# GpSimd takes the root and the routing weights of the second layer, the feed-forward fillers come in pairs, and the second tile's products of width 1 and its diagonals change places

## The chip, the cores and the metric

The kernel runs on the eight cores of one Trainium2 chip. Two cores share one of the four sequences: each computes 512 output rows of its own and works on a window of 1,024 rows. The cores do not talk to each other. The metric is the device time in microseconds of the slowest core.

Each core has five engines that run their own instruction streams and wait for one another by semaphores: TensorE (PE: matmuls; PEld is its weight load), VectorE (DVE), ScalarE (ACT), GpSimd (POOL) and SyncE (SP, which only starts DMAs here). PSUM has eight banks of 128x512 fp32 that TensorE fills and ScalarE or VectorE empties; GpSimd does not touch them here.

## The reference

Two layers, each on a normalized input. The first adds a linear recurrence with decay (wkv7) and a mixture of 8 experts; the second adds attention over a window of 64 and a mixture of 8 experts with a shared one. Cut to what the change touches:

```python
def step(S, inp):                       # wkv7, one step per token, heads of 64
    rt, dt, kt, vt, at, bt = inp
    sa = jnp.einsum('bhij,bhj->bhi', S, at)
    S = S * dt[:, :, None, :] + sa[..., None] * bt[:, :, None, :] + vt[..., None] * kt[:, :, None, :]
    y = jnp.einsum('bhij,bhj->bhi', S, rt)
    return (S, y)
...
# first layer's experts
w, idx = jax.lax.top_k(xf @ Wr, 2)
w = jax.nn.softmax(w, axis=-1)
y = jnp.einsum('neh,ehc->nec', jax.nn.silu(h) * g, W2)
...
# second layer
xn = _layernorm(x, axis=-1)             # (x - m) / sqrt(v + eps)
x = x + _L1_attn_ref(xn, ...) + _L1_ffn_ref(xn, ...)
# in _L1_ffn_ref
top_k_gates, top_k_idx = jax.lax.top_k(x_flat @ gate_w.T, 2)
top_k_gates = jax.nn.softmax(top_k_gates, axis=1)
gates = gates.at[jnp.arange(T)[:, None], top_k_idx].set(top_k_gates)
h = jnp.einsum('td,ehd->teh', x_flat, experts_w1)
expert_out = jnp.einsum('teh,edh->ted', jax.nn.silu(h), experts_w2)
selected = jnp.einsum('ted,te->td', expert_out, gates)
return (shared + selected).reshape(B, S, D)
```

## The kernel before

**The recurrence as matrices.** The window is cut in 8 chunks of 128 tokens; the recurrence inside a chunk becomes products of 128x128 matrices. Four such matrices for each chunk and head stand in the SBUF array `A` (128 x units x 4 x 128). The decay between two tokens is a product over the way between them, and it is built by levels: at level L (1, 2, 4, ... 64) the kernel multiplies blocks of width L on either side of a boundary, and of the full product only those blocks are kept. Level 0 gives the diagonals. Between two levels the factors `ra`, `bk` and the decays of blocks are multiplied on by one block width; the schedule calls this "grow" (two or three products on GpSimd, one on VectorE, line 1334).

**Tiles and groups.** The chunks are worked in two tiles of four. In the second tile, which the change touches, there are four groups: `c40`, `c41`, `c60`, `c61` (two chunks and one head each). A level of one group is 8 matmuls into one bank; the first pair is `c40` and `c41`, the second `c60` and `c61`.

**Keeping a level.** Step `("lev", L, pair)` fills the banks and `("keep", L, pair)` brings them into `A`. At level 0 ScalarE copies the whole bank (line 1028) and GpSimd clears what lies beyond the diagonal with an affine select (line 845), which computes a position from the partition and a pattern of steps and keeps or replaces the element. Levels 1 to 16 are laid over by VectorE's masked copy (`copy_predicated`, line 1236) with `level_mask`; levels 32 and 64 are copied block by block by ScalarE (line 953).

**The inverse.** While the second tile's levels run, the first tile's matrices are inverted in rounds of doubling width n: step `("inv", 0, n, "V")` (16 matmuls, copied by ScalarE, while VectorE transposes) and `("inv", 0, n, "D")` (16 matmuls, masked copy by VectorE, line 1380).

**Fillers.** Between these steps stand pieces of the first layer's experts: `hid` and `gate` (each three matmuls with 512 columns, of weights that ScalarE rounds, `w_hi`, and of which GpSimd forms the remainder, `w_lo`, line 839), `out`, `hid3`, `gate3`, `out3`. `filler(n)` takes the next n of them.

**What sets the order.** `schedule()` writes one list of steps, and every engine walks this list and issues its own part of each step in that order. `psum_plan` deals out banks in turn, one to eight, in the order in which the steps fill them; so a filler that moves also changes which bank each later product gets. A product waits (`wait_free`) until the one before it in its bank has been taken.

**The second layer.** It interleaves attention (`sc`, `pt`, `av`, `ctx`) with the experts of two halves p of the rows: `h1` (TensorE), a tanh on ScalarE, `hid1` on VectorE (line 1506), `y1` on TensorE, `sum1` on VectorE (line 1525). `f1` is GpSimd's split of an expert's weights (lines 899 and 901). `logit1` finds the two largest of 8 logits, `route1` makes the weights of the routing (ScalarE: exp of the gap; VectorE: lines 1192 to 1208, into `comb`). The second layer's normalization takes its root on ScalarE (line 1085) and its reciprocal on VectorE (line 1163), then VectorE applies it (line 1166).

## Time and profile before

| what | value |
|---|---|
| median of 3 runs | 309.64 us (308.61 to 310.4) |
| the profiled execution's own time | 310.59 us |
| its span on the slowest core | 308.4 us (all cores: 304.0 to 308.4) |
| mean granted TensorE clock, by core | 0.961 to 0.974 |
| TensorE busy | 278.5 us (90%), 2836 matmuls |
| VectorE busy | 182.8 us (59%), 441 instructions |
| ScalarE busy | 136.5 us (44%), 325 instructions |
| GpSimd busy | 128.4 us (42%), 202 instructions |

The span runs from the first to the last instruction of a core; the profiled execution's time is that of the device and includes what lies around the span. Busy TensorE also counts matmuls at the lower clock. The chain of waits of this profile reaches back only some 2 us from the end and is of no use here; the lists of waits and the timelines of the engines are.

### The profile page before, as it was taken

Reading aid. Unit: us, or ns where it says so; the run is one execution under the profiler, and the core shown is the slowest. Engines: PE = TensorE matmul, PEld = TensorE weight load, DVE = VectorE, ACT = ScalarE, POOL = GpSimd, SP = SyncE. Lnnn points to the kernel's source line nnn. Section 1 sums busy time; section 2 is a strip of 40 time slices with the busy share of each in tenths; the row PEclk is TensorE's granted clock in tenths of the full one; section 3 lists DMA queues with packets and bytes.
Section 4 is the critical chain, followed back from the end, with each engine's and each line's share of the span. In section 5 each row is a group of like instructions: output and inputs, shape, how many; then the busy total and the mean of one; then the engine's idle time right before and its main releaser. Section 6 shows DMA issues by size and latency. Waiting matters only on the chain. (4 is left out here: it accounts for less than half of the span.)

```text
span 308.4 us, 7541 instructions; the slowest of 8 cores (304.0 to 308.4 us)
## 1 busy us (share of the span) xinstructions
PE 278.5 (90%) x2836; PEld 228.9 (74%) x2836; DVE 182.8 (59%) x441; ACT 136.5 (44%) x325; POOL 128.4 (42%) x202
## 2 busy tenths in 40 slices
PE   6899899999988688979999997989959979999995
PEld 5434474558866577869888887868858969899994
DVE  4463676677657967623443363755954574667563
ACT  2434826358683211185224131464837442646340
POOL 7339747653747333416830005632312242423320
PEclk9999989999999979989999999899979999999999
DMA  6920000000000000000000005650000000000000
GB/s 157 327 100 0 3 1 0 3 0 3 2 0 2 0 2 3 3 2 3 2 2 2 0 3 192 231 191 2 2 0 4 0 0 2 19 2 3 0 2 17
DMA packets 3074, 9.95 MB, mean 32 GB/s; under 512 B 224, under 2 KB 1760, under 8 KB 2784
## 3 DMA queue, kind: packets, MB, share of 16 engines
q1 hardware_dynamic: 3040, 9.48, 9.4%
q8 instruction: 23, 0.38, 0.5%
q14 instruction: 11, 0.09, 0.1%
HBM read 9.22 MB, written 0.26 MB: 31 GB/s over the span
## 5 line engine op out<-in xcount | busy, mean ns | idle before, releaser
L1556 PE MATMUL bank<-experts,hid 128*128 128x128 f32 (+1 forms) x416 | 53.2, 294 | 6.6 <-DVE hid L1506 3.3
L1556 PEld LDWEIGHTS bank<-experts,hid 128*128 128x128 f32 (+1 forms) x416 | 48.8, 202 | 9.6 <-issue 8.2
L1556 PE MATMUL bank<-x_parts,F_parts 128*128 128x256 f32 (+1 forms) x270 | 52.3, 327 | 0.7 <-POOL F_parts L839 0.7
L1556 PEld LDWEIGHTS bank<-x_parts,F_parts 128*128 128x128 f32 x270 | 37.2, 190 | 6.9 <-issue 4.1
L1138 ACT ACTIVATE act<-bank 128x512 f32<-128x512 f32 x36 | 21.6, 613 | 24.3 <-PE bank L1556 23.9
L1556 PE MATMUL bank<-ra,bk 64*128 64x128 f32 (+1 forms) x292 | 23.0, 296 | 7.1 <-DVE A_layer L1236 4.5
L1556 PEld LDWEIGHTS bank<-ra,bk 64*128 64x128 f32 x292 | 19.9, 200 | 8.8 <-issue 7.4
L1506 DVE SCALAR_TENSOR_TENSOR hid<-act,bank 128x512 f32<-128x512 f32 x36 | 24.3, 680 | 1.9 <-ACT act L1138 1.7
L1124 ACT ACTIVATE bk<-bank,neg_max 128x128 f32<-128x128 f32 x64 | 17.4, 383 | 13.8 <-DVE neg_max L1488 13.8
L899 POOL CAST F_parts<-mix_chain 128x512 fp32r<-128x512 f32 x12 | 7.3, 611 | 37.9 <-issue 35.5
L939 ACT ACTIVATE xd_inv<-bank 128x512 f32<-128x512 f32 (+1 forms) x12 | 7.2, 597 | 33.7 <-PE bank L1556 33.7
L1236 DVE COPY_PREDICATED A_layer<-level_mask,bank 128x512 f32<-128x512 int32 (+1 forms) x28 | 21.6, 842 | 0.0
L939 ACT ACTIVATE mix_chain<-bank 128x128 f32<-128x128 f32 (+1 forms) x25 | 8.1, 341 | 24.4 <-PE bank L1556 24.4
L864 POOL TENSOR_TENSOR ra<-ra,block_decay 128x256 f32<-128x256 f32 x6 | 6.5, 1088 | 27.3 <-PE bank L1556 27.3
L1488 DVE TENSOR_REDUCE neg_max<-bank 128x4 f32<-128x512 f32 x16 | 10.3, 685 | 10.5 <-PE bank L1556 10.5
L1334 DVE TENSOR_TENSOR bk<-bk,block_decay 128x512 f32<-128x512 f32 x12 | 8.9, 741 | 12.1 <-PE bank L1556 12.1
L901 POOL TENSOR_TENSOR F_parts<-mix_chain,F_parts 128x512 fp32r<-128x512 f32 x12 | 15.3, 1278 | 1.0
L899 POOL CAST F_parts<-xd_inv 128x512 fp32r<-128x512 f32 x6 | 3.7, 612 | 27.7 <-issue 27.7
L1525 DVE SCALAR_TENSOR_TENSOR A_layer<-bank,A_layer 128x128 f32<-128x128 f32 x32 | 9.7, 343 | 9.1 <-PE bank L1556 9.1
L1556 PE MATMUL bank<-xd_inv,A_layer 64*64 64x64 f32 x352 | 14.1, 224 | 0.8 <-DVE A_layer L1236 0.5
L1556 PEld LDWEIGHTS bank<-xd_inv,mix_chain 64*64 64x64 f32 x352 | 12.1, 134 | 3.5 <-ACT xd_inv L939 2.4
L1556 PE MATMUL bank<-xd_inv,mix_chain 64*64 64x64 f32 x352 | 13.8, 221 | 0.6 <-ACT xd_inv L939 0.6
(234 smaller groups left out, 584.9 us busy)
## 6 DMA issues: line engine op xcount, KB each, us to landing
experts<-in_W SPq DMA_DIRECT2D x3, 768.0 KB, 13.2
experts<-in_F SPq DMA_DIRECT2D x1, 2304.0 KB, 10.3
mix_chain<-in_F SPq DMA_DIRECT2D x1, 1024.0 KB, 7.6
pack_proj<-in_pack_proj SPq DMA_DIRECT2D x1, 804.0 KB, 9.4
xd_inv<-in_F SPq DMA_DIRECT2D x1, 768.0 KB, 6.8
x_tile<-in_x SPq DMA_DIRECT2D x2, 256.0 KB, 3.7
mix_chain<-in_F SPq DMA_DIRECT2D x1, 512.0 KB, 5.5
pack_mix<-in_pack_mix SPq DMA_DIRECT2D x1, 485.0 KB, 7.2
```

Source lines behind the costliest of these rows:

```text
L864: pool.tensor_tensor(v, v, dv[:, :, 0:1].broadcast_to([P, G, L]), ALU.mult).then_inc(*makes(f"grown{T}"))
L899: pool.tensor_copy(hi, F1_of(n, n + 1)).then_inc(*makes("F1_rounded"))
L901: pool.tensor_tensor(lo, F1_of(n, n + 1), hi, ALU.subtract).then_inc(*makes("F1_split"))
L939: act.activation(dst, src, ACT.Copy).then_inc(*takes(name))
L1124: ins = act.activation(prob[:, n % 2, i, cols(u)], bank(f"sc{n}_{i}")[:, cols(u)], ACT.Exp, bias=neg_max[:, n % 2, i, u:u + 1])
L1138: act.activation(act0[:, i % 3, :], bank(f"h1_{i}")[:], ACT.Tanh, scale=0.5).then_inc(*makes("tanh_done"))
L1236: ins = dve.copy_predicated(dst, mask, src)
L1334: dve.tensor_tensor(v, v, dv[:, :, 1:2].unsqueeze(1).broadcast_to([P, 2, G, L]), ALU.mult).then_inc(*makes(f"grown{T}"))
L1488: dve.tensor_reduce(neg_max[:, n % 2, i, :], bank(f"sc{n}_{i}")[:].rearrange("p (u s) -> p u s", u=QUAD), AX.X, ALU.max, negate=True).then ...
L1506: dve.scalar_tensor_tensor(out=hid1[:, e % 4, 2 * (j % 2):2 * (j % 2) + 2, :].rearrange("p k t -> p (k t)"), in0=act0[:, i % 3, :], scalar ...
L1525: ins = dve.scalar_tensor_tensor(out=acc1[:, b, :], in0=bank(f"y1_{e}")[:, cols(b - b0)], scalar=comb[1][:, b, n - 1:n], in1=acc1[:, b, :] ...
L1556: return pe.matmul(dst, lhsT, rhs, start=start, stop=stop, skip_group_check=onto)
```

## The change

It has four parts.

1. **Fillers in pairs.** When `filler` takes a split `hid` as its last piece, it takes the `gate` behind it as well and owes one piece to the next call. Weights are split three pieces ahead instead of two. The number of pieces asked for after level 4 is 2 instead of 1.
2. **The second tile's levels 1 and 0.** The separate round of level 0 is gone. Level 1 and level 0 of each pair are now multiplied one behind the other. ScalarE copies level 1 into every second column of `A`, GpSimd's affine select keeps in each of those columns the one element that belongs to level 1, and VectorE lays level 0 over with the identity as its mask.
3. **The second root of the second layer's normalization** is a power of -0.5 on GpSimd with one Newton step, and takes the place of ScalarE's root and VectorE's reciprocal.
4. **The second layer's routing weights.** ScalarE takes a tanh of half the gap, and GpSimd forms the two weights, their products with the one-hot rows and the sum. VectorE keeps the comparison that makes the one-hot rows and does it behind the two largest logits.

```diff
-AHEAD = 2
+AHEAD = 3
...
+    owed = 0
+
     def filler(n):
-        taken = []
-        while n:
+        nonlocal owed
+        taken, owed, n = [], max(owed - n, 0), max(n - owed, 0)
+        while n > 0:
             taken.append(fill.pop(0))
             n -= taken[-1][0] not in ("w_hi", "w_lo")
+            if n == 0 and taken[-1][0] == "hid" and taken[-1][1] >= SPLIT_FROM:
+                owed, n = 1, 1
         return taken
...
-    for L, n in zip([0] + LEVELS, [LEVELS[1], None, *LEVELS[2:], None]):
-        s += [("lev", L, one), ("lev", L, two)]
-        if L:
-            s.append(("grow", L, 1))
+    for L, n in zip(LEVELS, [*LEVELS[1:], None]):
+        if L == LEVELS[0]:
+            s += [("lev", 1, one), ("lev", 0, one), ("keep", 1, one), ("lev", 1, two), ("lev", 0, two), ("grow", 1, 1), ("keep", 1, two)]
+        else:
+            s += [("lev", L, one), ("lev", L, two), ("grow", L, 1)]
         s += [("inv", 0, n, "V")] if n else []
-        s.append(("keep", L, one))
-        s += filler(2 if L in LEVELS[:2] else 1) if L < LEVELS[-1] else []
+        s.append(("keep", L if L > 1 else 0, one))
+        s += filler({1: 2, 2: 2, 4: 2}.get(L, 1)) if L < LEVELS[-1] else []
         s += [("inv", 0, n, "D")] if n else []
-        s.append(("keep", L, two))
+        s.append(("keep", L if L > 1 else 0, two))
...
+                if kind == "keep" and arg[0] == 1 and arg[1][0] in TILE_GROUPS[1]:
+
+                    for g in arg[1]:
+                        pool.wait_ge(*is_taken(f"lev1_{g}"))
+                        v = second(A[:, units(g)].rearrange("p u s t -> p (u s) t"), 1)
+                        pool.affine_select(out=v, in_=v, compare_op=ALU.is_equal, fill=0.0, base=0,
+                                           pattern=[[0, v.shape[1]], [-2, HALF], [0, 1]], channel_multiplier=1).then_inc(*makes("diagonal_cut"))
...
+                if kind == "ln1_root" and arg[0] == 1:
+
+                    lo, hi = ENDS[1]
+                    var, r, t = rstd[:, lo:hi], root[:, lo:hi], root_sq[:, lo:hi]
+                    pool.wait_ge(*made("norm_var1", 2))
+                    pool.tensor_tensor(r, var, minus_half[:, lo:hi], ALU.pow).then_inc(*makes("root_step"))
+                    pool.wait_ge(*made("root_step", 1))
+                    pool.tensor_tensor(t, r, r, ALU.mult).then_inc(*makes("root_step"))
+                    pool.wait_ge(*made("root_step", 2))
+                    pool.tensor_tensor(t, t, var, ALU.mult).then_inc(*makes("root_step"))
+                    pool.wait_ge(*made("root_step", 3))
+                    pool.tensor_scalar(t, t, -0.5, 1.5, ALU.mult, ALU.add).then_inc(*makes("root_step"))
+                    pool.wait_ge(*made("root_step", 4))
+                    pool.tensor_tensor(var, r, t, ALU.mult).then_inc(*makes("norm_rstd1"))
+                if kind == "route1":
+
+                    p = arg[0]
+                    b0, b1 = own_chunks(p)
+                    nb, b = b1 - b0, slice(b0, b1)
+                    pool.wait_ge(*made("top_exp1", p + 1))
+                    for j, sign in enumerate((-1.0, 1.0)):
+                        ins = pool.tensor_scalar(top_w[:, j, b], top_exp[:, b], 0.25 * sign, 0.25, ALU.mult, ALU.add)
+                    ins.then_inc(*makes("top_w_step1"))
+                    pool.wait_ge(*made("top_w_step1", p + 1))
+                    pool.wait_ge(*made("hot_ready1", p + 1))
+                    for j in range(2):
+                        ins = pool.tensor_tensor(hot[:, j, b], hot[:, j, b], top_w[:, j, b].unsqueeze(2).broadcast_to([P, nb, NE]), ALU.mult)
+                    ins.then_inc(*makes("hot_step1"))
+                    pool.wait_ge(*made("hot_step1", p + 1))
+                    pool.tensor_tensor(comb[1][:, b], hot[:, 0, b], hot[:, 1, b], ALU.add).then_inc(*makes("comb_ready1"))
...
+                if kind == "keep" and arg[0] == 1 and arg[1][0] in TILE_GROUPS[1]:
+
+                    for g in arg[1]:
+                        act.wait_ge(consts, 1)
+                        act.wait_ge(*is_filled(f"lev1_{g}"))
+                        dst = second(A[:, units(g)].rearrange("p u s t -> p (u s) t"), 1)
+                        n = dst.shape[1]
+                        act.activation(dst, bank(f"lev1_{g}")[:, 0:n * HALF].rearrange("p (s g t) -> p s g t", s=n, t=1), ACT.Copy).then_inc(*takes(f"lev1_{g}"))
...
                     for g in arg[1]:
-                        if 0 < arg[0] < LATE_FROM[g]:
+                        if arg[0] == 0 and g in TILE_GROUPS[1]:
+
+                            dve.wait_ge(*is_filled(f"lev0_{g}"))
+                            dve.wait_ge(*made("diagonal_cut", CUT_ORDER.index(g) + 1))
+                            settle(dve)
+                            dst = A[:, units(g)].rearrange("p u (q s) t -> p (u q) s t", s=2)[:, :, 0, :]
+                            n = dst.shape[1]
+                            dve.copy_predicated(dst, ident[:].bitcast(I32).unsqueeze(1).broadcast_to([P, n, P]),
+                                                bank(f"lev0_{g}")[:, 0:n * P].rearrange("p (s t) -> p s t", s=n)).then_inc(*takes(f"lev0_{g}"))
+                        if g in TILE_GROUPS[0] and 0 < arg[0] < LATE_FROM[g] or 1 < arg[0] < LATE_FROM[g]:
                             early_level(arg[0], g)
```

How the instructions of three engines stand in a row, before and after. First GpSimd at the head of the second tile, before the change. The A_layer rows are the selections, the ra and block_decay rows one "grow", the F_parts rows splits of weights.

```order
L839 TENSOR_TENSOR F_parts<-experts,F_parts 128x128
L845 AFFINE_SELECT A_layer<-A_layer 128x4x128 x2
L839 TENSOR_TENSOR F_parts<-experts,F_parts 128x128
L845 AFFINE_SELECT A_layer<-A_layer 128x4x128 x2
L864 TENSOR_TENSOR ra<-ra,decay 128x256
L866 TENSOR_TENSOR ra<-ra,decay 128x256
L867 TENSOR_TENSOR block_decay<-decay 128x256
```

The same place after the change:

```order
L848 TENSOR_TENSOR F_parts<-experts,F_parts 128x128
L855 AFFINE_SELECT A_layer<-A_layer 128x512 x2
L882 TENSOR_TENSOR ra<-ra,decay 128x256
L884 TENSOR_TENSOR ra<-ra,decay 128x256
L885 TENSOR_TENSOR block_decay<-decay 128x256
L855 AFFINE_SELECT A_layer<-A_layer 128x512 x2
L848 TENSOR_TENSOR F_parts<-experts,F_parts 128x128 x2
```

The first two selections now stand ahead of the grow and the other two behind it, and their tile is every second column of `A`.

Second, TensorE from the turned chunks of the first tile (`ident,bk`) to level 4, before the change. The rows with dx_k and bk are level 0, those with ra and bk the other levels (16 matmuls are both pairs), xd_inv with A_layer is V and xd_inv with mix_chain is D of the inverse, and x_parts with F_parts is a filler (three matmuls) or two (six).

```order
L1732 MATMUL bank<-ident,bk 128x128 x8
L1556 MATMUL bank<-x_parts,F_parts 128x512 x3
L1556 MATMUL bank<-dx_k,bk 128x128 x16
L1556 MATMUL bank<-xd_inv,A_layer 64x64 x16
L1556 MATMUL bank<-x_parts,F_parts 128x512 x3
L1556 MATMUL bank<-xd_inv,mix_chain 64x64 x16
L1556 MATMUL bank<-ra,bk 128x128 x16
L1556 MATMUL bank<-x_parts,F_parts 128x512 x6
L1556 MATMUL bank<-ra,bk 128x128 x16
L1556 MATMUL bank<-xd_inv,A_layer 64x64 x16
L1556 MATMUL bank<-experts,hid 128x128 x8
L1556 MATMUL bank<-x_parts,F_parts 128x512 x3
```

And after it:

```order
L1809 MATMUL bank<-ident,bk 128x128 x8
L1633 MATMUL bank<-x_parts,F_parts 128x512 x6
L1633 MATMUL bank<-ra,bk 128x128 x8
L1633 MATMUL bank<-dx_k,bk 128x128 x8
L1633 MATMUL bank<-ra,bk 128x128 x8
L1633 MATMUL bank<-dx_k,bk 128x128 x8
L1633 MATMUL bank<-xd_inv,A_layer 64x64 x16
L1633 MATMUL bank<-x_parts,F_parts 128x512 x6
L1633 MATMUL bank<-xd_inv,mix_chain 64x64 x16
L1633 MATMUL bank<-ra,bk 128x128 x16
L1633 MATMUL bank<-xd_inv,A_layer 64x64 x16
L1633 MATMUL bank<-experts,hid 128x128 x8
```

Levels 1 and 0 stand together ahead of the inverse's first V, and the filler behind `out` (experts,hid) in the round of level 2 has left it.

Third, VectorE in the first expert half of the second layer, before the change: hid1, the routing (top_sum to the sum of hot), the copies of `pt` (ra), the reduction of `sc` (neg_max), `sum1` (bank,A_layer), the norm (rstd and x_tile,moments,rstd).

```order
L1506 SCALAR_TENSOR_TENSOR hid<-act,bank 128x512
L1192 TENSOR_SCALAR top_sum<-top_exp 128x2
L1194 RECIPROCAL top_w<-top_sum 128x2
L1196 TENSOR_TENSOR top_w<-top_w,top_exp 128x2
L1199 TENSOR_TENSOR hot<-expert_no,top_atf 128x16 x2
L1205 TENSOR_TENSOR hot<-hot,top_w 128x16 x2
L1208 TENSOR_TENSOR A_layer<-hot 128x16
L1498 COPY ra<-bank 128x512 x2
L1506 SCALAR_TENSOR_TENSOR hid<-act,bank 128x512
L1488 TENSOR_REDUCE neg_max<-bank 128x4 x2
L1525 SCALAR_TENSOR_TENSOR A_layer<-bank,A_layer 128x128 x2
L1163 RECIPROCAL rstd<-rstd 128x2
```

And after it:

```order
L1583 SCALAR_TENSOR_TENSOR hid<-act,bank 128x512
L1575 COPY ra<-bank 128x512 x2
L1583 SCALAR_TENSOR_TENSOR hid<-act,bank 128x512
L1565 TENSOR_REDUCE neg_max<-bank 128x4 x2
L1602 SCALAR_TENSOR_TENSOR A_layer<-bank,A_layer 128x128 x2
L1226 TENSOR_SCALAR A_layer<-x_tile,moments,rstd 128x128 x2
```

Eight instructions of the routing and the reciprocal are gone from between hid1 and the norm; the comparison of them now stands behind `logit1`.

## Rows read from the trace of the kernel before

**Rows 1.** TensorE's waits: what it waited for, us in total, times, longest.

```profile
PE bank L1556 <- DVE A_layer L1236: 5.0, 6, 2.7
```

**Rows 2.** Windows: us, busy (x instructions) by engine, granted clock, DMA share, GB/s.

```profile
110.00:112.00 2.00, 2.00 (x22) 1.78 (x19) 0.00 (x0) 0.00 (x0) 0.00 (x0) 0.50 0.00 0
```

**Rows 3.** TensorE's timeline, second tile: start, us, what, idle before and releaser.

```profile
99.48 1.18 PE L1556 MATMUL bank<-ra,bk 64*128 64x128 f32 x16 [0.59 <-DVE A_layer L1236]
...
108.74 3.29 PE L1556 MATMUL bank<-ra,bk 64*128 64x128 f32 x32 [2.65 <-DVE A_layer L1236]
...
123.74 1.15 PE L1556 MATMUL bank<-xd_inv,A_layer 64*64 64x64 f32 x32
124.82 0.96 PE L1556 MATMUL bank<-x_parts,F_parts 128*128 128x512 f32 x3
125.71 1.15 PE L1556 MATMUL bank<-xd_inv,mix_chain 64*64 64x64 f32 x32
```

**Rows 4.** VectorE's timeline, second tile.

```profile
102.00 0.97 DVE L1334 TENSOR_TENSOR bk<-bk,block_decay 128x512 f32<-128x512 f32 x1
...
107.31 2.43 DVE L1236 COPY_PREDICATED A_layer<-level_mask,bank 128x512 f32<-128x512 int32 x2
...
113.56 1.29 DVE L1236 COPY_PREDICATED A_layer<-level_mask,bank 128x512 f32<-128x512 int32 x2
```

**Rows 5.** ScalarE's timeline, head of the second tile.

```profile
91.40 0.60 ACT L939 ACTIVATE xd_inv<-bank 128x512 f32<-128x512 f32 x1
91.89 2.06 ACT L1028 ACTIVATE A_layer<-bank 128x512 f32<-128x512 f32 x4
```

**Rows 6.** GpSimd's timeline: selections at the start and in the second tile.

```profile
3.64 0.65 POOL L755 TENSOR_SCALAR_AFFINE_SELECT level_mask<-level_mask 128x64 f32<-128x64 f32 x1
...
6.12 0.36 POOL L755 TENSOR_SCALAR_AFFINE_SELECT level_mask<-level_mask 128x64 f32<-128x64 f32 x1
...
92.55 1.23 POOL L845 TENSOR_SCALAR_AFFINE_SELECT A_layer<-A_layer 128x512 f32<-128x512 f32 x2 [4.09 <-ACT A_layer L1028]
```

**Rows 7.** GpSimd's timeline: the grow of level 1.

```profile
95.55 0.85 POOL L864 TENSOR_TENSOR ra<-ra,decay 128x256 f32<-128x256 f32 x1 [0.17 <-PE bank L1556]
96.36 1.29 POOL L866 TENSOR_TENSOR ra<-ra,decay 128x256 f32<-128x256 f32 x1
97.61 0.61 POOL L867 TENSOR_TENSOR block_decay<-decay 128x256 f32<-128x256 f32 x1
```

**Rows 8.** VectorE's timeline, first expert half of the second layer.

```profile
216.77 0.16 DVE L1192 TENSOR_SCALAR top_sum<-top_exp 128x2 f32<-128x2 f32 x1
...
217.93 1.25 DVE L1205 TENSOR_TENSOR hot<-hot,top_w 128x16 f32<-128x16 f32 x2
...
219.31 1.28 DVE L1498 COPY ra<-bank 128x512 f32<-128x512 f32 x2
...
223.01 2.08 DVE L1166 TENSOR_SCALAR A_layer<-x_tile,moments,rstd 128x128 f32<-128x128 f32 x2
```

**Rows 9.** TensorE's timeline, experts of the second layer.

```profile
218.91 1.16 PE L1556 MATMUL bank<-dx_k,A_layer 32*128 32x128 f32 x16
...
225.78 3.45 PE L1556 MATMUL bank<-experts,hid 128*128 128x128 f32 x16 [2.86 <-DVE hid L1506]
...
252.64 2.02 PE L1556 MATMUL bank<-experts,hid 128*128 128x128 f32 x16 [1.67 <-issue]
```

**Rows 10.** GpSimd's timeline: small operations, and splits beside the routing and norm.

```profile
150.52 0.20 POOL L780 TENSOR_TENSOR group_head<-every 128x4 f32<-128x4 f32 x1
...
217.79 1.27 POOL L901 TENSOR_TENSOR F_parts<-mix_chain,F_parts 128x512 fp32r<-128x512 f32 x1
...
223.05 0.61 POOL L899 CAST F_parts<-mix_chain 128x512 fp32r<-128x512 f32 x1 [3.98 <-issue]
```

**Rows 11.** VectorE's timeline: the routing of the second half of the rows.

```profile
250.27 0.15 DVE L1192 TENSOR_SCALAR top_sum<-top_exp 128x2 f32<-128x2 f32 x1
...
251.86 1.28 DVE L1506 SCALAR_TENSOR_TENSOR hid<-act,bank 128x512 f32<-128x512 f32 x2
```

45 lines of the change are left out of this document (31 added, 14 removed).

## The prediction

> **What bounds the kernel now.** I first read busy shares: TensorE works 278.5 of 308.4 us, VectorE 182.8, GpSimd 128.4, so only what makes TensorE work longer, slower or stand counts. Then TensorE's list of waits: its largest entry, 5.0 us in six pieces, is for VectorE's masked copies into A (line 1236) [rows 1]. The timeline puts them at the second tile's products (88 to 137 us). The longest stand there, 2.65 us, ends at 108.74, and the 32 matmuls behind it take 3.29 us where 16 took 1.18 at 99.48 [rows 3]: the granted clock of that stretch is 0.50, the lower level, 1.2 GHz [rows 2]. A stand is paid twice. The second long one, 2.86 us, ends at 225.78 and waits for VectorE's hid; again the matmuls behind are slow (3.45 us for 16 that take 2.02 at 252.64) [rows 9].
>
> Below, "products L" are the second tile's matmuls of width L, "first" and "second pair" their two halves of 16 matmuls. A pair fills two PSUM banks, one a group, and at its start waits until both have been taken by their readers.
>
> **The selections.** Before, the order is: copy of the L=0 product by ScalarE, GpSimd's triangular selection over 4 runs of 128 columns, VectorE's masked copy of L=1. After, ScalarE copies L=1, GpSimd keeps one element in each column of that, and VectorE lays L=0 over by a contiguous identity mask. The numbers of elements are the same (128x512 four times on each engine); the shapes are not.
>
> VectorE gains. Its copy of one group costs 1.21 us at widths 1 and 2 (2.43 for two) and 0.65 from width 4 on (1.29 for two) [rows 4]. The identity mask has runs of 128, so I take 0.65: 4 x 0.56 = 2.3 us less. Bounds: nothing (still 1.21) to 2.3.
>
> ScalarE writes every second column instead of whole rows. No row shows such a write; the four copies of 2.06 us [rows 5] are the nearest. I take no change; bounds 0 to +0.5 us each.
>
> GpSimd loses, and this is the term that decides. The selection is told its position by a pattern; the new one has 8 x 64 steps with an innermost length of 1, so 512 runs. The masks made at the start have the same kind of pattern on 64 elements: 64 runs of 1 take 0.65 us, 16 runs of 4 take 0.36 us. That is 0.29 us for 48 runs, 6.0 ns a run. The selection over 4 runs of 128 takes 0.61 us (1.23 for two), which leaves 0.72 ns an element and 0.22 us fixed [rows 6]. The new one: 0.22 + 512 x (6.0 + 0.72) ns = 3.66 us. Bounds: 0.61 (only elements count) to 4.0. I take 3.66: the masks' tile is one evenly stepped run, as the new one is, and still costs by its pattern.
> The Trainium skill (GPSIMD Engine Reference, 7. Performance pitfalls for Q7 kernels) states that reads with a step over 8 bytes cost 2.9 cycles an element rather than 1.9. The new step is just 8 bytes, so the page makes an estimate of 0.8 us a selection, and 306.5 us in all, rival 1; the mask rows speak against it.
>
> **Where it lands.** ScalarE's copies start at 91.89 behind a copy of the inverse's product (91.40) that now comes later [rows 5]; so the first starts at 91.4 and the first selection at 92.0. GpSimd then runs in order: two selections, the three steps of "grow" (0.85 + 1.29 + 0.61 = 2.75 us [rows 7]), two selections. The last bank of L=0 needs the fourth selection and VectorE's copy (0.65), and the second pair of L=2 waits for that bank. It starts at 92.0 + 4c + 2.75 + 0.65 + 0.2 = 95.6 + 4c, c being one selection. With 3.66 that is 110.2, against 99.48 before [rows 3]: **+10.7 us**. The first pair of L=2 needs grow: 92.0 + 2c + 2.1 = 101.4, so TensorE stands from 102.5 to 110.2, longer than either stand of before, and meets the lower clock: the second pair takes 2.2 instead of 1.1 us and the inverse behind it a little more. VectorE's chain to L=4, 7.7 us from its grow at 102.00 to the last copy's end at 109.74 [rows 4], hangs on that pair's end; so **+1.3** by L=8, with a second stand of 3 us before the second pair of L=4 that replaces the one ending at 108.74. Queued behind the long selections on GpSimd are the splits of hid 9's weights, due at L=4; behind VectorE's waits for them the copy of D's product and gate 8, which nobody asks for before the same pair.
>
> With c = 0.61 the formula gives 98.0, and other work is later: VectorE needs TensorE's D product before it lays the last diagonals, which comes out at 100.0, still half a microsecond behind 99.48. So the reordering alone buys nothing here.
>
> **Fillers in pairs.** The matmuls are the same. hid 9 leaves the L=2 round, where TensorE stands for VectorE anyway, and lengthens the L=4 round (0.9 us, in the 1.3 above). gate 10 leaves the L=16 round for that of L=8. In a round V starts at 123.74, the filler at 124.82 and D at 125.71 [rows 3]: D waits for ScalarE's copy of V, and the filler lies in that gap. Taken out, D starts no earlier; added in another round, it costs its 0.9 us. **+0.9**. gate 11 moves into a stand for ScalarE and ends no later: 0.
>
> The pairs also make the rounds of L=8 and L=16 exactly eight banks long, so the second pair of each needs both copies of the round before and not one: 0.65 us later twice; L=32 sheds its 0.4. **+0.9**. The late copies of ScalarE absorb some: **-0.3**. Preparing split weights three steps ahead frees hid 7 0.7 us sooner, but the banks it is followed by are freed by ScalarE's turned copies; 0. Sum of the second tile: 10.7 + 1.3 + 0.9 + 0.9 - 0.3 = **+13.5 us**.
>
> **Root and routing weights.** From 216.77 until the copies of pT start at 219.31 VectorE does the routing, eight instructions; two of them take 1.25 us [rows 8] where a split of GpSimd runs beside them [rows 10]. All but the comparison, 0.25 us and moved ahead, go to GpSimd. Behind stand the copies of pT, hid, the reduction, the sum, the norm and the hid for which TensorE waits: 6.5 us from 219.31 to 225.78 [rows 8, 9]. The norm's two instructions take 2.08 us beside GpSimd's next split (from 223.05 [rows 10]); run before it they are, by estimate, 0.4, and the reciprocal goes, 0.2: so 4.6 us. The chain starts at 216.9, but after pT (1.28) and hid (0.6) the reduction must wait for the products of 218.91 [rows 9], from 218.8 to 220.2: 216.9 + 4.6 + 1.4 = 222.9. TensorE arrives at 225.78 - 2.86 = 222.92, so its stand of 2.86 goes, and with it 1.3 to 1.4 us of lower clock: **-4.2**. What is late next is the copy of pT behind y1, as before.
> The routing of the second half of the rows runs from 250.27 to 251.86 [rows 11] ahead of the hid for which TensorE waits 1.67 us until 252.64 [rows 9]. Less the moved comparison and the time until TensorE is free, **-1.1**. Bounds of both: 0 to 5.9.
>
> GpSimd can carry it: its small operations cost 0.20 us, and with waits the routing takes 1.2, the root's five 1.4 [rows 10]. The routing delays the split that ended at 219.06 to 219.4; the root follows and is ready at 220.8, 1.1 us before VectorE asks. No row shows a power on any engine; the bounds are 0.2 (a product on four columns, the nearest row) and 1.27 us (a subtraction on 512) [rows 10]; even the second is hardly late, and I take 0.2. ScalarE sheds its root and two table loads in a stretch where it then waits for VectorE: 0.
>
> **Sum.** +13.5 - 4.2 - 1.1 = +8.2 us. The profiled execution took 310.59 us (span 308.4), 0.95 over the median of 309.64. On its own time that is 318.8; on the median's, which I predict, **318 us**. Without the selections' term the rest is -3.1.
>
> **Rivals.**
> 1. Selections cheap (c = 0.61). For it: the tile is one run of 512 and the element count is unchanged. Against it: the mask rows. Stage +2.2 (0.5 late at L=2, then 0.2, 1.8, -0.3), halves -5.3: 306.5 us, faster. It decides below c = 1.1, from where 4c counts.
> 2. Selections in between (c = 1.5 to 2.5): 95.6 + 8 = 103.6, so +4.1, +2.3 for clock and rounds, -5.3: 310.7, from 308.5 to 313.
> 3. The power stalls GpSimd. VectorE's norm, hid and y1 stand in a row behind the root. Before, the norm ran at 223.01 [rows 8], after it is asked for at 221.9 and ready at 220.8; a power over 1.3 us makes it late, and from 2.5 to 3 us on it runs no sooner than before beside the same split, so that the stand and the lower clock return and the 4.2 are lost. For it: an operation no row shows, in a queue. Against: 256 elements in all. With dear selections 322.2 us; with cheap ones 310.7.
> The Trainium skill (GPSIMD Engine Reference, 2.1 Instruction dispatch) says that the first call to a freshly loaded kernel adds some 6 us; no row here shows one.
>
> **How the numbers follow.** Forecast 0.66 (own range 314 to 321.5), rival 1 0.17, rival 2 0.09, rival 3 0.08. No change means within 0.5% (308.1 to 311.2), about what a measurement of this kernel can tell. Faster: rival 1 and a little of rival 2, 0.19; same: half of rival 2, 0.06; slower 0.75. Below 307.5 lies most of rival 1 (0.12), above 322 some of rival 3 (0.07); the range is 307.5 to 322.
>
> **What would show it.** GpSimd's four selections near 3.7 us each and the second pair of L=2 near 110; two low-clock stretches between 103 and 125; the second tile's turn 13 us later than 139. After it, no stand for hid of over 0.5 us in the first expert half, norm instructions under 0.7 us for two. Wrong if a selection takes under 1.1 us, if the power takes over 1.3, or if TensorE still stands near y1's third product.

## The result, and the profile after

The changed kernel takes **315.94 us** (median of 4 runs, 315.01 to 318.32) against 309.7 us for the kernel before in the same comparison: a ratio of 1.022, 95% interval 1.015 to 1.029. That is +6.2 us, slower, where 318 and +8.2 had been forecast; the interval lies well above 1, but reaches below and above a difference of 2%. The profiled execution took 315.01 us with a span of 313.3 (before: 310.59 and 308.4), so +4.4 and +4.9 between the two profiles.

| | before | after |
|---|---|---|
| slowest core's span, all cores | 308.4 (304.0 to 308.4) | 313.3 (310.4 to 313.3) |
| mean granted clock, by core | 0.961 to 0.974 | 0.951 to 0.967 |
| TensorE busy | 278.5 (90%) | 274.9 (88%) |
| VectorE busy | 182.8, 441 instructions | 176.8, 428 |
| ScalarE busy | 136.5, 325 | 133.6, 322 |
| GpSimd busy | 128.4, 202 | 143.9, 218 |

TensorE is busy for less and the kernel is longer: what was added is time in which TensorE stands. Its list of waits names the place at once (columns as in [rows 1]):

```profile
PE bank L1633 <- DVE A_layer L1394: 9.0, 2, 6.3
PE bank L1633 <- DVE A_layer L1298: 4.0, 3, 2.0
```

Line 1394 is VectorE's identity copy, which lays the diagonals over in the second tile. But VectorE is only the last hand in a row. GpSimd's timeline of the second tile, which answers to [rows 6, 7] (start, us, what, idle before and releaser):

```profile
89.10 8.13 POOL L855 TENSOR_SCALAR_AFFINE_SELECT A_layer<-A_layer 128x512 f32<-128x512 f32 x2 [3.44 <-ACT A_layer L1080]
97.20 0.85 POOL L882 TENSOR_TENSOR ra<-ra,decay 128x256 f32<-128x256 f32 x1
98.00 0.84 POOL L884 TENSOR_TENSOR ra<-ra,decay 128x256 f32<-128x256 f32 x1
98.80 0.61 POOL L885 TENSOR_TENSOR block_decay<-decay 128x256 f32<-128x256 f32 x1
99.36 8.11 POOL L855 TENSOR_SCALAR_AFFINE_SELECT A_layer<-A_layer 128x512 f32<-128x512 f32 x2
```

Four selections, two at 8.13 and two at 8.11 us: some 4.06 us each, where two took 1.23 together before [rows 6]. GpSimd works there without a break. VectorE's timeline shows who waits for it, and also a product of its own that is held up beside the first selections (2.60 us for an instruction that takes 0.69 elsewhere):

```profile
90.60 2.60 DVE L1411 TENSOR_TENSOR bk<-bk,decay 128x512 f32<-128x512 f32 x1 [1.56 <-PE bank L1633]
...
103.57 0.72 DVE L1394 COPY_PREDICATED A_layer<-ident,bank 128x512 f32<-128x512 int32 x1 [2.47 <-POOL A_layer L855]
107.61 0.73 DVE L1394 COPY_PREDICATED A_layer<-ident,bank 128x512 f32<-128x512 int32 x1 [3.31 <-POOL A_layer L855]
110.87 0.69 DVE L1411 TENSOR_TENSOR bk<-bk,block_decay 128x512 f32<-128x512 f32 x1 [2.53 <-PE bank L1633]
```

TensorE's timeline, which answers to [rows 3], with the last round and the turn of the second tile:

```profile
81.37 1.04 PE L1767 MATMUL bank<-ident,A_layer 128*128 128x128 f32 x8
...
98.25 1.97 PE L1633 MATMUL bank<-xd_inv,mix_chain 64*64 64x64 f32 x32 [2.80 <-DVE A_layer L1394]
100.15 2.08 PE L1633 MATMUL bank<-ra,bk 64*128 64x128 f32 x16
108.48 2.08 PE L1633 MATMUL bank<-ra,bk 64*128 64x128 f32 x16 [6.25 <-DVE A_layer L1394]
...
118.97 1.16 PE L1633 MATMUL bank<-ra,bk 64*128 64x128 f32 x16 [2.02 <-DVE A_layer L1298]
...
125.33 1.16 PE L1633 MATMUL bank<-ra,bk 64*128 64x128 f32 x16
...
146.45 2.06 PE L1633 MATMUL bank<-ra,bk 64*128 64x128 f32 x32 [0.93 <-ACT A_layer L1001]
149.96 1.07 PE L1767 MATMUL bank<-ident,A_layer 128*128 128x128 f32 x8 [1.46 <-ACT A_layer L1001]
```

And the clock, in windows (us, busy by engine, granted clock, DMA share, GB/s), which answers to [rows 2]:

```profile
98.00:112.00 14.00, 7.50 (x92) 6.92 (x94) 4.00 (x7) 0.00 (x0) 11.43 (x8) 0.50 0.00 1
...
121.00:124.00 3.00, 3.00 (x20) 2.36 (x17) 1.95 (x4) 1.45 (x4) 2.35 (x5) 0.52 0.00 0
```

The second pair of L=2 starts at 108.48, with the clock at its lower level (0.50, 1.2 GHz) for all of 98 to 112: its 16 matmuls take 2.08 us where 1.18 stood at 99.48 [rows 3].

In the second layer the picture is the opposite. TensorE, then GpSimd with the routing of the first half of the rows and the root, then VectorE's norm:

```profile
229.03 1.16 PE L1633 MATMUL bank<-dx_k,A_layer 32*128 32x128 f32 x16
...
233.24 2.02 PE L1633 MATMUL bank<-experts,hid 128*128 128x128 f32 x16 [0.19 <-issue]
...
257.39 2.02 PE L1633 MATMUL bank<-experts,hid 128*128 128x128 f32 x16
```

```profile
226.75 0.39 POOL L946 TENSOR_TENSOR hot<-hot,top_w 128x16 f32<-128x16 f32 x2
...
229.31 0.73 POOL L925 TENSOR_TENSOR root<-rstd,minus_half 128x2 f32<-128x2 f32 x1
...
230.96 0.20 POOL L933 TENSOR_TENSOR rstd<-root,root_sq 128x2 f32<-128x2 f32 x1
```

```profile
231.95 0.59 DVE L1226 TENSOR_SCALAR A_layer<-x_tile,moments,rstd 128x128 f32<-128x128 f32 x2
```

The stand of 2.86 us ahead of the hid's product is 0.19, and its 16 matmuls take 2.02 instead of 3.45 us [rows 9]. The norm's two instructions take 0.59 instead of 2.08 [rows 8]. The power (L925) takes 0.73 us.

**A table by stage.** The cores of one execution begin their work up to 3 us apart (the first product that waits for a hid, some 36 us in, starts at 34.4 to 37.5 us before), and single cores meet the lower clock in places where the others don't. So two spans of slowest cores hide what a stage costs. I took from TensorE's timeline of each of the eight cores three marks: that first product behind a hid (37.49 on core 0 before), the turn of the first tile and the turn of the second tile (the products of the identity with A; 84.16 and 139.14 on core 0 before, 81.37 and 149.96 after), and the end of the span. The medians over the eight cores, us:

| stage | before | after | difference | forecast |
|---|---|---|---|---|
| first mark to the first tile's turn | 45.3 | 44.5 | -0.8 | 0 |
| first turn to second turn | 55.2 | 68.6 | +13.4 | +13.5 |
| second turn to the end | 169.8 | 163.1 | -6.7 | -5.3 |

The three sum to +5.9, near the +6.2 of the medians. On the slowest cores of the two profiles the second turn is only 10.8 us later, though the second stage is 13.6 longer there. Of the rest, 0.8 is the front, 0.7 an earlier first mark (36.84 against 37.49), and 1.4 the first stage of core 0 before: it took 46.7 us, with a mean granted clock of 0.80 between 34 and 40 us, where the seven others had 45.3. The stages compare like with like.

### The profile page after: what moved, and what is told of

It reads as the page before. It is cut to its first block and busy times, and to the rows that moved or that the text cites. A ratio compares the mean times of both kernels' runs of the same rounds, so it can differ in the third digit from the quotient of the medians.

```text
span 313.3 us, 7541 instructions; the slowest of 8 cores (310.4 to 313.3 us)
## 1 busy us (share of the span) xinstructions
PE 274.9 (88%) x2836; PEld 226.7 (72%) x2836; DVE 176.8 (56%) x428; ACT 133.6 (43%) x322; POOL 143.9 (46%) x218
## 5 line engine op out<-in xcount | busy, mean ns | idle before, releaser
L1633 PE MATMUL bank<-x_parts,F_parts 128*128 128x256 f32 (+1 forms) x270 | 50.8, 324 | 2.2 <-issue 2.2
L1633 PE MATMUL bank<-experts,hid 128*128 128x128 f32 (+1 forms) x416 | 50.4, 283 | 2.4 <-DVE hid L1479 0.8
L1633 PEld LDWEIGHTS bank<-experts,hid 128*128 128x128 f32 (+1 forms) x416 | 46.2, 193 | 5.4 <-issue 3.8
L1633 PEld LDWEIGHTS bank<-x_parts,F_parts 128*128 128x128 f32 x270 | 37.9, 192 | 7.7 <-issue 4.4
L1633 PE MATMUL bank<-xd_inv,mix_chain 64*64 64x64 f32 x352 | 14.6, 229 | 4.7 <-DVE A_layer L1394 2.8
L1633 PEld LDWEIGHTS bank<-xd_inv,mix_chain 64*64 64x64 f32 x352 | 12.9, 142 | 7.2 <-issue 4.9
L855 POOL TENSOR_SCALAR_AFFINE_SELECT A_layer<-A_layer 128x512 f32<-128x512 f32 x4 | 16.2, 4080 | 3.4 <-ACT A_layer L1080 3.4
L1298 DVE COPY_PREDICATED A_layer<-level_mask,bank 128x512 f32<-128x512 int32 (+1 forms) x24 | 16.7, 760 | 0.0
L1633 PE MATMUL bank<-xd_inv,A_layer 64*64 64x64 f32 x352 | 15.1, 235 | 0.3 <-DVE xd_inv L1457 0.3
L1479 DVE TENSOR_TENSOR hid<-act,bank 128x512 f32<-128x512 f32 x12 | 8.2, 685 | 12.1 <-ACT act L1131 9.2
L1411 DVE TENSOR_TENSOR bk<-bk,block_decay 128x512 f32<-128x512 f32 x12 | 8.3, 695 | 11.8 <-PE bank L1633 11.8
```

The source lines that it names most:

```text
L855: pool.affine_select(out=v, in_=v, compare_op=ALU.is_equal, fill=0.0, base=0, pattern=[[0, v.shape[1]], [-2, HALF], [0, 1]], channel_multi ...
L1298: ins = dve.copy_predicated(dst, mask, src)
L1411: dve.tensor_tensor(v, v, dv[:, :, 1:2].unsqueeze(1).broadcast_to([P, 2, G, L]), ALU.mult).then_inc(*makes(f"grown{T}"))
L1479: dve.tensor_tensor(hid[:, j % 2, k % PAIR_TILES, :], act0[:, act_half[f"h0_{k}"], :], bank(f"g0_{k}")[:], ALU.mult).then_inc(*takes(f"g0_ ...
L1633: return pe.matmul(dst, lhsT, rhs, start=start, stop=stop, skip_group_check=onto)
```

## The experiments

The theory going in: the loss is GpSimd's selection, which pays for each innermost run of its pattern; root and routing give what was forecast. The rivals: the reordered round costs by itself (banks, pairs); the selection pays for its step of two elements, not for its runs; and the parts hang together.

**Root and routing alone.** The edit:

```diff
-                if kind == "ln1_root":
+                if kind == "ln1_root" and arg[0] == 0:
...
+                if kind == "ln1_root" and arg[0] == 1:
...
+                    pool.tensor_tensor(r, var, minus_half[:, lo:hi], ALU.pow).then_inc(*makes("root_step"))
...
+                if kind == "route1":
```

> The kernel before with one part alone: root of the second layer's norm and the second rows' routing weights on GpSimd (Tanh on ScalarE for the gap). By the prediction's terms the stand of 2.86 us ahead of the second layer's hid goes with its lower clock (-4.2) and the routing of the second rows gives another 1.1: 304.4 us (304.0 to 306.0), ratio 0.983, against 309.7. The step from y1(0,2) stands under 0.5 us. Rival: the time was only moved to the turn of the last rows or to GpSimd's power, then 308 or more and a new stand of over 1 us on GpSimd's root or comb.

Measured: 304.58 us, ratio 0.981 (0.978 to 0.984) to 310.8. By stage (medians of eight cores) 45.3, 55.2 and 164.1: nothing ahead of the second turn, -5.7 behind it. The stand is gone, on the slowest core:

```profile
223.12 2.02 PE L1596 MATMUL bank<-experts,hid 128*128 128x128 f32 x16 [0.19 <-issue]
...
227.03 0.44 PE L1890 MATMUL bank<-ident,A_layer 128*128 128x128 f32 x2 [1.01 <-DVE ra L1538]
```

What is late next is VectorE's copy (1.01 us), as it was before. This part is a gain by itself, and no other kernel tried here is faster. How much of it the root gives and how much the routing, no run separates.

**The fillers' rule alone.**

```diff
-AHEAD = 2
+AHEAD = 3
...
+            if n == 0 and taken[-1][0] == "hid" and taken[-1][1] >= SPLIT_FROM:
+                owed, n = 1, 1
```

> The kernel before with the fillers' rule alone: a hid piece is taken together with its gate piece, and the weights' low part is split three products ahead instead of two. Two theories. The prediction's: nothing in the first tile, +0.9 in the second tile's rounds where a gate moves away from the copies it hid, so 310 to 310.8. The rival, from the trace of the kernel after: the stand of 0.65 us on the split weights ahead of the second tile goes and products in pairs spare 0.7 us before it, so 308.3 to 309.3 (ratio 0.995 to 0.999).

Measured: 311.96 us, ratio 1.003 (1.001 to 1.005), slower by 1.2 us of medians. Both theories were half right: by stage 44.5 (-0.8), 57.4 (+2.2) and 169.3 (-0.5). The pairs give in the first tile, where products fill small stands, and cost in the second. In its rounds the inverse's second product (D, 90.16) now waits for ScalarE's copy, where before a filler lay in that gap, and the products of L=4 (108.45) wait 3.22 us where it was 2.65 [rows 3]. On core 1:

```profile
88.32 1.15 PE L1561 MATMUL bank<-xd_inv,A_layer 64*64 64x64 f32 x32
90.16 1.15 PE L1561 MATMUL bank<-xd_inv,mix_chain 64*64 64x64 f32 x32 [0.70 <-ACT xd_inv L944]
...
108.45 3.79 PE L1561 MATMUL bank<-ra,bk 64*128 64x128 f32 x32 [3.22 <-DVE A_layer L1241]
```

**The second tile alone**, without pairs and without root and routing:

```diff
+            s += [("lev", 1, one), ("lev", 0, one), ("keep", 1, one), ("lev", 1, two), ("lev", 0, two), ("grow", 1, 1), ("keep", 1, two)]
...
+                        pool.affine_select(out=v, in_=v, compare_op=ALU.is_equal, fill=0.0, base=0,
+                                           pattern=[[0, v.shape[1]], [-2, HALF], [0, 1]], channel_multiplier=1).then_inc(*makes("diagonal_cut"))
...
+                            dve.copy_predicated(dst, ident[:].bitcast(I32).unsqueeze(1).broadcast_to([P, n, P]),
```

> The kernel before with the second tile's new first levels alone (1-wide products by ScalarE's copy and GpSimd's selection, diagonals laid over by VectorE, the fillers' counts in the rounds). If the second tile costs what the trace of the kernel after shows there (13.0 us from its first product to its turn, 0.9 of them by the gate that the pairs move), 321.5 us (320 to 323), ratio 1.035 to 1.042. Rival: the parts hang together (the later start of everything uncovers or hides other work) and the second tile alone costs under 9 us: 318 or less.

Measured: 326.0 us, ratio 1.049 (1.046 to 1.053), more than either theory. By stage 45.3, 69.8 (+14.6) and 170.0. So the tile costs 1.2 us more without the pairs than with them, the reverse of what pairs do on the old levels. The trace has a stand that the changed kernel doesn't have, the 1.39 us for hid in the second row (core 1):

```profile
111.56 2.08 PE L1588 MATMUL bank<-ra,bk 64*128 64x128 f32 x16 [6.25 <-DVE A_layer L1349]
...
118.27 1.77 PE L1588 MATMUL bank<-experts,hid 128*128 128x128 f32 x16 [1.39 <-DVE hid L1434]
```

Without pairs gate 8 comes one round later, right ahead of the expert product, and that needs a hid which VectorE makes only behind its masked copies.

**Root, routing and pairs, old levels.** The two edits above together.

> Everything of the change but the second tile's levels: root and routing weights on GpSimd and the fillers in pairs. If the parts add up, it is the sum of the two runs alone: 304.4 by the first and between -0.7 and +0.9 by the second, so 303.7 to 305.3, ratio 0.981 to 0.986, and faster than both kernels. Rival: the second layer's gain depends on the late start that the second tile gives it, then 307 or more.

Measured: 306.86 us, ratio 0.988 (0.983 to 0.994). By stage 44.5, 57.4 and 163.2: each stage is that of the parts alone (the second tile 57.4 as with pairs alone). So the second layer's gain doesn't depend on the late start. Why the time lies above the expected 305.3 is shown only in part: the stages add up to 0.5 us more than those of root and routing alone, the median times differ by 2.3.

**Everything but root and routing.**

> The changed kernel without root and routing on GpSimd: the second tile's levels and the fillers in pairs. If the parts simply add up (15.2 for the tile alone, 1.2 for the pairs alone, over 310.8), 327 us. If the pairs give something inside the longer waits of the new second tile (in the trace of the tile alone its rounds take 66.3 us against 65.1 with the pairs, and VectorE's hid is waited for 1.39 us), 321 to 323.5, which is the changed kernel plus the 6.2 that root and routing alone gave.

Measured: 323.66 us, ratio 1.040 (1.038 to 1.043). By stage 44.5, 68.6 and 169.2. The parts do not simply add: by stage the pairs give 0.8 + 1.2 + 0.8 = 2.8 us on the slow tile and cost 0.9 on the old one (by the median times 2.3 and 1.2). Against this kernel, the changed one is 6.1 us shorter behind the second turn: that is root and routing, here 0.4 more than alone, which is less than single cores of one execution differ by in that stage (2.2 us).

**A product instead of the selection**, in the changed kernel, same engine, same place, same elements:

```diff
-                        pool.affine_select(out=v, in_=v, compare_op=ALU.is_equal, fill=0.0, base=0,
-                                           pattern=[[0, v.shape[1]], [-2, HALF], [0, 1]], channel_multiplier=1).then_inc(*makes("diagonal_cut"))
+                        v = v[:, :, :, 0]
+                        pool.tensor_tensor(v, v, level_mask[:, 0, :].unsqueeze(1).broadcast_to([P, v.shape[1], HALF]), ALU.mult).then_inc(*makes("diagonal_cut"))
```

> The changed kernel, with GpSimd's four selections of the second tile replaced by a product with the 0/1 mask of the 1-wide level, in place, on the same engine and at the same place. Theory: the second tile's 13 us are the selections' 4.07 us each. GpSimd's own products of 128x512 in that tile take 0.84 us, so each should take 0.8 to 1.0, the second pair of L=2 is fed some 9 to 12 us sooner, the long stretch of low clock goes, and the kernel takes 304 to 306.5 us (the prediction's case of cheap selections plus what was mis-sized by 2). Rival: the round as it is now written (bank turns, gates in pairs, VectorE's second layer of copies) costs most of it, then 311 or more.

Measured: 306.89 us, ratio 0.988 (0.986 to 0.991): 0.4 above the expected range, 9 us below the changed kernel. GpSimd and VectorE on the slowest core:

```profile
91.49 2.55 POOL L856 TENSOR_TENSOR A_layer<-A_layer,level_mask 128x512 f32<-128x512 f32 x2 [3.44 <-ACT A_layer L1080]
...
96.62 2.55 POOL L856 TENSOR_TENSOR A_layer<-A_layer,level_mask 128x512 f32<-128x512 f32 x2
```

```profile
92.98 1.60 DVE L1411 TENSOR_TENSOR bk<-bk,decay 128x512 f32<-128x512 f32 x1 [1.56 <-PE bank L1633]
```

A product takes 1.27 us, not 0.84: I had taken the duration of a product on 256 elements (line 884) for one on 512. VectorE's product is still held beside it, 1.60 us. The rival that the round as written costs most of the 13 us is out: the second tile takes 57.6 us with it.

**The same selection by another pattern.**

```diff
+                        v = v[:, :, :, 0]
                         pool.affine_select(out=v, in_=v, compare_op=ALU.is_equal, fill=0.0, base=0,
-                                           pattern=[[0, v.shape[1]], [-2, HALF], [0, 1]], channel_multiplier=1).then_inc(*makes("diagonal_cut"))
+                                           pattern=[[0, v.shape[1]], [-2, HALF]], channel_multiplier=1).then_inc(*makes("diagonal_cut"))
```

> The changed kernel, with the same selection of the same elements, but its pattern given as 8 runs of 64 and not as 512 runs of one. If GpSimd pays per innermost run of the pattern (64 runs of one 0.65 us, 16 runs of four 0.36 us before), a selection takes 0.6 to 0.8 us here and the kernel 304 to 306.5. Rival: it pays for the stride of two elements or for the comparison is_equal, then a selection keeps 4.07 us and the kernel 315 to 317.

Measured: 305.58 us, ratio 0.983 (0.981 to 0.985), 10.4 us under the changed kernel by leaving out one pair of numbers that describes a dimension of length one. On its slowest core:

```profile
89.71 1.29 POOL L856 TENSOR_SCALAR_AFFINE_SELECT A_layer<-A_layer 128x512 f32<-128x512 f32 x2 [3.44 <-ACT A_layer L1081]
...
93.95 1.28 POOL L856 TENSOR_SCALAR_AFFINE_SELECT A_layer<-A_layer 128x512 f32<-128x512 f32 x2
```

```profile
91.21 0.69 DVE L1412 TENSOR_TENSOR bk<-bk,decay 128x512 f32<-128x512 f32 x1 [1.56 <-PE bank L1634]
91.23 1.38 POOL L883 TENSOR_TENSOR ra<-ra,decay 128x256 f32<-128x256 f32 x1 [0.23 <-PE bank L1634]
...
92.44 1.35 DVE L1395 COPY_PREDICATED A_layer<-ident,bank 128x512 f32<-128x512 int32 x2
```

```profile
97.51 1.18 PE L1634 MATMUL bank<-ra,bk 64*128 64x128 f32 x16 [1.12 <-DVE A_layer L1395]
...
99.70 1.80 PE L1634 MATMUL bank<-experts,hid 128*128 128x128 f32 x16
```

0.64 us a selection. Elements, step, comparison and engine are the same; what changed is that the innermost dimension of length one is gone, from the pattern and from the view of the data (`v[:, :, :, 0]`), so that 512 runs of one became 8 of 64. The stage from turn to turn is 56.7, 11.9 below the changed kernel. That shows the cause, though not whether the pattern's runs or the view's are what is paid for.

**The costs by themselves.** On GpSimd, one after the other near the start of the kernel with root and routing:

```diff
+            link(pool.affine_select(out=v, in_=v, compare_op=ALU.is_equal, fill=0.0, base=0, pattern=[[0, 8], [-2, HALF], [0, 1]], channel_multiplier=1))
+            v = v[:, :, :, 0]
+            link(pool.affine_select(out=v, in_=v, compare_op=ALU.is_equal, fill=0.0, base=0, pattern=[[0, 8], [-2, HALF]], channel_multiplier=1))
...
+            link(pool.affine_select(out=f4, in_=f4, compare_op=ALU.is_ge, fill=0.0, base=0, pattern=[[0, 16], [4, 32]], channel_multiplier=-1))
```

> A measurement, its own time is not compared: the kernel with root and routing on GpSimd, and on GpSimd at its start, with nothing beside it that shares its tiles, one after the other, twice: the selection as the change has it (512 runs of one, every second column), the same with 8 runs of 64, 8 runs of 64 over adjoining columns, 4 runs of 128 over adjoining columns, 16 runs of 32 over every fourth column, and the product with a mask over every second column and over adjoining ones. By the theory of runs: 3.5 to 4.1 us, then 0.6 to 0.8 for all other selections, 0.8 to 1.0 for the products. By the theory of the step: every selection and product over every second column like the first or at least twice its form over adjoining ones.

Measured, the first turn, in that order: 512 runs of one; 8 runs of 64 over every second column; the same over adjoining columns; 4 runs of 128; 16 runs of 32 over every fourth column; then, from the second turn, the product over every second column and over adjoining ones.

```profile
12.44 4.08 POOL L766 TENSOR_SCALAR_AFFINE_SELECT A_layer<-A_layer 128x512 f32<-128x512 f32 x1
16.59 0.68 POOL L768 TENSOR_SCALAR_AFFINE_SELECT A_layer<-A_layer 128x512 f32<-128x512 f32 x1
17.33 0.66 POOL L770 TENSOR_SCALAR_AFFINE_SELECT A_layer<-A_layer 128x512 f32<-128x512 f32 x1
18.06 0.64 POOL L771 TENSOR_SCALAR_AFFINE_SELECT A_layer<-A_layer 128x512 f32<-128x512 f32 x1
18.76 1.11 POOL L773 TENSOR_SCALAR_AFFINE_SELECT A_layer<-A_layer 128x512 f32<-128x512 f32 x1
...
31.13 1.29 POOL L774 TENSOR_TENSOR A_layer<-A_layer,level_mask 128x512 f32<-128x512 f32 x1
32.50 1.26 POOL L775 TENSOR_TENSOR A_layer<-A_layer,level_mask 128x512 f32<-128x512 f32 x1
```

The second turn repeats the selections within 0.03 us but for the first, which took 4.42; the two products took 1.61 and 1.59 in the first turn.

From 8 to 512 runs a selection goes from 0.68 to 4.08: 3.40 us for 504 runs, 6.7 ns a run. A step of two elements (8 bytes) costs 0.02 to 0.03 us, nothing to speak of. The theory of the step is out for this change. A step of four elements (16 bytes), though, costs 1.11 against 0.68, and its eight more runs explain only 0.05 of that.
The Trainium skill (GPSIMD Engine Reference, 7. Performance pitfalls for Q7 kernels) sets the border at a step of 8 bytes and the price at about half again; here 8 bytes are still cheap and 16 bytes cost 1.6 times as much, so the trace agrees.

**The split three products ahead, without pairs**, beside root and routing (`AHEAD = 3` alone).

> Root and routing on GpSimd, and the weights' low part split three products ahead instead of two, without the pairs. In the trace of the kernel before TensorE stands 0.65 us for GpSimd's split weights ahead of the second tile. If the split ahead is what took that stand away in the pairs' run, 303.9 us (ratio 0.978 to 0.980, against 0.9807 without it). If it was the pairs, the stand stays and the ratio is 0.9807 as without it.

Measured: 304.65 us, ratio 0.981 (0.979 to 0.984), the same as without it. The stand of 0.65 us for the split weights is indeed gone, and the next one has grown from 0.35 to 1.16. On core 1, whose first turn is at 82.10:

```profile
83.77 0.94 PE L1596 MATMUL bank<-x_parts,F_parts 128*128 128x512 f32 x3
84.72 1.16 PE L1596 MATMUL bank<-dx_k,bk 64*128 64x128 f32 x16
87.04 1.16 PE L1596 MATMUL bank<-dx_k,bk 64*128 64x128 f32 x16 [1.16 <-ACT A_layer L1086]
```

The second 16 of these products start 4.9 to 5.0 us behind the first turn with the earlier split (87.04 - 82.10) and without it (89.11 - 84.16 before): ScalarE's turned copies free their bank. So the gain of 0.8 us ahead of the first turn in the pairs' kernels is the pairs' order of products.

**The fast selection without pairs.** The fast pattern, root and routing, the new levels, fillers as before:

> The changed kernel with the selection by 8 runs of 64 and without the pairs and the earlier split. With the pairs it took 0.983 of the kernel before. On the old levels the pairs cost 0.8% (0.9884 against 0.9807), beside the slow selections they gave 0.9% (1.0404 against 1.0494). Theory: pairs help only where TensorE waits long in the rounds, and with fast selections it doesn't, so without them 303.5 us (ratio 0.975 to 0.980). Rival: the new levels as such want pairs (hid ahead of the copies that VectorE has to make), then 306 to 308 (ratio 0.986 to 0.992).

Measured: 309.43 us, ratio 0.996 (0.993 to 0.999): the rival, and a little beyond it. My theory, that pairs only help where the selections are slow, is out. By stage 45.3, 58.8 (56.9 to 59.4 over the cores) and 164.3. TensorE on core 2, and VectorE on core 1, where the same product stands 2.65 us for this hid:

```profile
101.55 2.77 PE L1629 MATMUL bank<-experts,hid 128*128 128x128 f32 x16 [2.64 <-DVE hid L1475]
```

```profile
101.25 2.41 DVE L1294 COPY_PREDICATED A_layer<-level_mask,bank 128x512 f32<-128x512 int32 x2
103.48 0.70 DVE L1475 TENSOR_TENSOR hid<-act,bank 128x512 f32<-128x512 f32 x1
```

The gate comes one round late, so hid stands on VectorE behind two masked copies of width 2 (1.2 us each), the expert product stands 2.65 us on it, and the clock falls on most cores: the 16 matmuls took 2.77 us here, against 1.80 with pairs, without a wait (99.70 above). What the old levels do without, the new ones need: the old ones had a round more for fillers ahead of L=2, so the same gate was done by then.

**The same with the split three ahead:**

> As the kernel with the selection by 8 runs of 64 and without pairs, but the weights' low part split three products ahead. If the stand of 0.65 us ahead of the second tile goes by that, 0.5 to 0.8 us under that kernel, and the fastest of all here: 302.8 (ratio 0.973 to 0.978); if the split ahead comes in the way of GpSimd's selections and products in the rounds, equal to it or up to 0.5 above.

Measured: 309.01 us, ratio 0.995 (0.993 to 0.997), the same as the one before within its interval. It confirms the last two findings and neither of my figures.

**The 1-wide products on VectorE alone:**

```diff
+                            dve.tensor_tensor(dst, bank(f"lev1_{g}")[:, 0:n * HALF].rearrange("p (s g) -> p s g", s=n),
+                                              level_mask[:, 0, :].unsqueeze(1).broadcast_to([P, n, HALF]), ALU.mult).then_inc(*takes(f"lev1_{g}"))
```

> As that one with the split three ahead, but the 1-wide products of the second tile go by one product of VectorE with the level's mask, straight from the bank, instead of ScalarE's copy and GpSimd's selection. One instruction of 0.7 to 0.75 us on VectorE takes the place of 0.57 on ScalarE, 0.65 on GpSimd and two handovers. If VectorE has room there (in the trace with 8 runs of 64 it stands 1.6 us ahead of its first 512-wide product), within 0.5 us of the kernel with the selection; rival: four more instructions on VectorE, 2.9 us, push its identity copies and hid 9 back, then 1 to 2.5 us slower.

Measured: 310.0 us, ratio 0.998 (0.996 to 1.000), 1.0 us over the kernel with the selection. The product takes 0.64 us (1.28 for two), but the four of them load the engine that is already the last hand of the round:

```profile
85.27 1.28 DVE L1374 TENSOR_TENSOR A_layer<-bank,level_mask 128x512 f32<-128x512 f32 x2
```

That lies within the rival's 1 to 2.5, at its lower end, but the intervals of the two ratios overlap (0.996 to 1.000, 0.993 to 0.997). What is shown is that the product on VectorE is no gain. The row is from core 6.

**Which version to keep.** Root and routing alone, 304.58 us (0.981), beats both the kernel before and the changed kernel. The changed kernel with the fast pattern (305.58, 0.983) is not to be told from it by the intervals. The gain is the second layer's in both; the new levels give nothing even with cheap selections: 0.8 us less ahead of the first turn and 1.5 us more in the second tile (56.7 against 55.2). Against the old levels with the same pairs (306.86, 0.988) the tile is 0.7 us shorter (56.7 against 57.4), and the times are not to be told apart.

## Why the prediction was right, and where it missed

- **The selection** (3.66 us each, from 64 and 16 runs on 64 elements). The mechanism was right: 4.06 measured, and 0.64 with 8 runs. The term was undersized by 0.4 each since a run costs 6.7 ns, not 6.0. The upper bound of 4.0 was passed.
- **Its place in the order.** First selection 7.8 us behind the first turn (92.0 - 84.16): measured 7.7. Grow 2.75: measured 2.2, with a second step of 0.84 instead of 1.29. Before, VectorE's product of bk ran until 96.96 beside that step (from 96.36); now it has ended at 93.20. Second pair of L=2 at 26.0 us behind the turn: measured 27.1 (108.48 - 81.37), so +11.8 us instead of +10.7: four selections add 1.6, grow takes 0.6 away.
- **The rounds behind it** (+2.8 to the turn: 1.3, 0.9, 0.9, -0.3). From the second pair of L=2 to the first of L=8 it was 15.9 us before and is 16.9, +1.0 for 1.3 (99.48 to 115.34, 108.48 to 125.33). From there to the first products of L=64 it was 18.7 and is 21.1: +2.4 for 1.5 (0.9 + 0.9 - 0.3). From there to the turn it was 5.1 and is 3.5: -1.6, for 0. The rule for pairs takes away the filler that lay between the last products and the turn (137.70 to 139.14), but a wait of 1.46 us for ScalarE stands in its place, so that is worth nothing. The 1.6 lie in the products of L=64 themselves: before, the second pair stood 0.89 us for ScalarE and ran in part at the lower clock (3.6 us from the start of the first pair to the filler); now both pairs run in one piece of 2.06 us.
- **VectorE and ScalarE in the tile.** Identity copy 0.65: 0.68 to 0.74. ScalarE's strided copy unchanged: 2.27 for four instead of 2.06, within the bounds, +0.05 each.
- **The clock.** Forecast: two low stretches between 103 and 125. Found: one that lasts from before 98 to 112 and more, and one at 121 to 124. The first came some 6 us earlier (granted 0.78 from 96 to 97, 0.50 from 97 to 98): two stands, the second of 2.80 us for line 1394, lie already ahead of 98.25, and I had only placed the one ahead of the second pair.
- **Fillers in pairs.** Right in the second tile: alone they cost 2.2 us there for 1.8 (0.9 + 0.9) forecast. Missed: I priced them only there. They give 0.8 us ahead of the first turn, which I had at 0; and on the new levels they give by having gate and hid in time, which I had as "nobody asks for" them. The prediction compared before with after and could not see that the new levels without pairs are worse still.
- **The split three ahead**: 0, as the banks behind it are freed by ScalarE. Right, for the reason given.
- **Root and routing**: -4.2 and -1.1. From y1's products to the next turn (218.91 to 229.07 before, 229.03 to 235.09 after) 10.2 became 6.1: -4.1. The second product at 257.39 is 4.75 us late where the stretch ahead of it is 6.0 late (229.07 to 235.09): -1.3. Together -5.7 alone, -6.1 in the changed kernel, for -5.3.
- **The power** (0.2 taken, 0.2 to 1.27 the bounds): 0.73 us. The root is ready at 231.16 and VectorE takes it at 231.95, 0.8 us ahead and not 1.1. No stall. The Trainium skill's 6 us for a first call (GPSIMD Engine Reference, 2.1 Instruction dispatch) did not show: the power starts at 229.31, where the split ahead of it ends, and ran in 0.73 us.
- **Rival 1** (cheap selections, 306.5): the kernel that makes them cheap took 305.58, and its second tile costs +1.5 over before, where the rival had +2.2. "The reordering alone buys nothing" holds.

In sum: +8.2 forecast, +6.2 measured, well within the forecast's own range. That the second tile was right to 0.1 us is luck, as errors cancelled (+1.1 up to the second pair of L=2, -1.0 behind it); the misses that remained are the front, -0.8, and the stretch behind the second turn, -1.4, where root and routing gave 0.8 more than said and the pairs 0.6.

## What to carry to other kernels

Before moving work to GpSimd, count the innermost runs of its selection pattern, not only its elements, and drop dimensions of length one from pattern and view. Where a rule for fillers is changed together with the order of the stage they fill, price it in both orders: here it costs 0.9 us by stage in one (1.2 by the median times) and gives 2.3 to 3.9 us in the other. And compare executions stage by stage over all cores, since starts that differ by 3 us and a dip of the clock on one core are as large as the terms in question.
